# Graph layer on one core: destination values spread by TensorE, later weight loads, a last edge step on all 128 partitions

## What was changed

The broadcast loads of the destinations (`dst_row_i`, 256 KB a step) are gone. TensorE makes the same rows in PSUM, by a matmul of a destination column, broadcast, with the identity, and ScalarE copies them from there. The weights and the first node rows are issued when all parts of the fill have landed. The last edge step gathers and scatters on all 128 partitions: the partitions without edges have source index 0 and the dummy rows as destination.

```diff
-        dst_row_i = [sb(f"dst_row_i{k}", [P, ROWS], i32) for k in range(ER)]
+        ps_dst = ps_h[0:2]
...
         def load_edges(eng, s):
-            eng.dma_start(dst_row_i[k][0:parts, 0:parts * TILES],
-                          dst[first:first + parts * TILES].rearrange("(o n) -> o n", o=1).to_broadcast([parts, parts * TILES])).then_inc(edge_in[k], 16)
             eng.dma_start(attr[k][0:parts, :, :], edge_attr[first:first + parts * TILES, :].rearrange("(p j) f -> p j f", j=TILES)).then_inc(edge_in[k], 16)
...
             def load_indices():
+                sp.wait_ge(last_set, 1)
...
                 fill_table(part)
+            for r in range(FR):
+                sp.wait_ge(table_filled[r], 16 * len(range(r, FILL_PARTS, FR)))
             load_weights()
...
         def _(pool):
+            nc.gpsimd.memset(src_i[:, STEPS - 1, :], 0).then_inc(last_set, 1)
...
             def gather_x(s, j):
-                nc.gpsimd.indirect_dma_start(xs[k][0:parts, j, :], None, x,
-                                             bass.IndirectOffsetOnAxis(src_i[0:parts, s, j:j + 1], 0)).then_inc(gathered[k], 16)
+                nc.gpsimd.indirect_dma_start(xs[k][:, j, :], None, x,
+                                             bass.IndirectOffsetOnAxis(src_i[:, s, j:j + 1], 0)).then_inc(gathered[k], 16)
...
             def scatter_sums(s):
-                    nc.gpsimd.indirect_dma_start(table, bass.IndirectOffsetOnAxis(where_i[k][0:parts, j:j + 1], 0),
-                                                 sums[k][0:parts, j, :], None, compute_op=ALU.add).then_inc(scattered, 16)
+                    nc.gpsimd.indirect_dma_start(table, bass.IndirectOffsetOnAxis(where_i[k][:, j:j + 1], 0),
+                                                 sums[k][:, j, :], None, compute_op=ALU.add).then_inc(scattered, 16)
...
         # ScalarE
-                    act.wait_ge(edge_in[s % ER], 32 * (s // ER + 1))
+                    act.wait_ge(es_spread, s + 1)
-                    nc.scalar.activation(dst_row[0:parts, :, 0:parts],
-                                         dst_row_i[s % ER][0:parts, 0:parts * TILES].rearrange("p (q j) -> p j q", j=TILES), ACT.Copy).then_inc(es_row, 1)
+                    nc.scalar.activation(dst_row[0:parts, :, 0:parts], ps_dst[s % 2][0:parts, :].rearrange("p (j q) -> p j q", j=TILES)[:, :, 0:parts],
+                                         ACT.Copy).then_inc(es_row, 1)
                     if s + ER < STEPS:
-                        act.wait_ge(es_row, s + 1)
...
         # VectorE
+                    if s == STEPS - 1:
+                        nc.vector.tensor_copy(where_i[s % SR][:, :], dummy_row[:, :]).then_inc(es_rest, 1)
+                        dve.wait_ge(es_rest, 1)
...
         # TensorE
+                if stat is not None:
+                    s, parts = stat, parts_of(stat)
+                    if s == 0:
+                        pe.wait_ge(es_dst, 1)
+                        pe.wait_ge(ident_ready, 1)
+                    if s >= 2:
+                        pe.wait_ge(es_row, s - 1)
+                    for j in range(TILES):
+                        last_spread = nc.tensor.matmul(ps_dst[s % 2][0:parts, j * P:j * P + parts], dst_f[0:parts, s, j:j + 1].to_broadcast([parts, parts]),
+                                                       ident[0:parts, 0:parts], start=(j == 0), stop=(j == TILES - 1))
+                    last_spread.then_inc(es_spread, 1)
```

More of the change, by code:

```diff
@@ L200, in gnn_layer @@
         ps_cnt = [ps_g, ps_x]
+        ps_dst = ps_h[0:2]
         params_in, weights_in, consts_set, ident_ready, prep = sem("params_in"), sem("weights_in"), sem("consts_set"), sem("ident_ready"), sem("prep")
         bf1_folded, parts_ready, fill_ready, table_filled = sem("bf1_folded"), sem("parts_ready"), sem("fill_ready"), [sem(f"table_filled_{k}") for k in range(FR)]
-        index_in, edge_in, gathered = sem("index_in"), [sem(f"edge_in_{k}") for k in range(ER)], [sem(f"gathered_{k}") for k in range(GR)]
+        last_set, index_in, edge_in, gathered = sem("last_set"), sem("index_in"), [sem(f"edge_in_{k}") for k in range(ER)], [sem(f"gathered_{k}") for k in range(GR)]
         es_raw, es_mv, es_neg, es_u, es_raw2, es_mv2 = (sem(n) for n in ("es_raw", "es_mv", "es_neg", "es_u", "es_raw2", "es_mv2"))
@@ L209, in gnn_layer @@
         es_root, es_guess, es_half, es_off = (sem(n) for n in ("es_root", "es_guess", "es_half", "es_off"))
-        es_dst, es_row, es_same, es_dummy, es_cnt, es_move, es_where, es_sum, es_out = (sem(n) for n in ("es_dst", "es_row", "es_same", "es_dummy", "es_cnt", "es_move", "es_where", "es_sum", "es_out"))
+        es_rest, es_dst, es_spread, es_row, es_same, es_dummy, es_cnt, es_move, es_where, es_sum, es_out = (sem(n) for n in ("es_rest", "es_dst", "es_spread", "es_row", "es_same", "es_dummy", "es_cnt", "es_move", "es_where", "es_sum", "es_out"))
         scattered = sem("scattered")
@@ L360, in gather_x @@
             def gather_x(s, j):
-                k, parts = s % GR, parts_of(s)
+                k = s % GR
                 if s == 0 and j == 0:
@@ L367, in gather_x @@
                 nc.gpsimd.nop(nofuse=True)
-                nc.gpsimd.indirect_dma_start(xs[k][0:parts, j, :], None, x,
-                                             bass.IndirectOffsetOnAxis(src_i[0:parts, s, j:j + 1], 0)).then_inc(gathered[k], 16)
+                nc.gpsimd.indirect_dma_start(xs[k][:, j, :], None, x,
+                                             bass.IndirectOffsetOnAxis(src_i[:, s, j:j + 1], 0)).then_inc(gathered[k], 16)
             def scatter_sums(s):
-                k, parts = s % SR, parts_of(s)
+                k = s % SR
                 pool.wait_ge(es_where, s + 1)
@@ L666, in edge_period @@
                     last_raw.then_inc(es_raw2, 1)
-                    dve.wait_ge(edge_in[s % ER], 32 * (s // ER + 1))
+                    dve.wait_ge(edge_in[s % ER], 16 * (s // ER + 1))
                     if s >= 1:
```

## The computation

```python
h = relu(layernorm(x))                    # without gamma and beta
xn = layernorm(h, g1, b1)
msg = relu(xn[src] + edge_attr)           # one row of 128 for each edge
aggr = segment_sum(msg, dst, num_segments=N)
t = (1.0 + eps_gin) * xn + aggr
t = relu(t @ Wg1 + bg1) @ Wg2 + bg2
h2 = h + t
f = gelu(layernorm(h2, g2, b2) @ Wf1 + bf1) @ Wf2 + bf2
out = x + h2 + f
```

## The kernel as it stood

| what | before |
|---|---|
| time, median of 3 runs | 1302.58 us |
| profiled execution: its time / its span | 1302.67 / 1300.9 us |
| PE, DVE, ACT, POOL busy | 84%, 79%, 70%, 87% of the span |
| TensorE clock granted, mean | 0.911 of full speed |
| first scatter issued, last scatter landed | 105.17 us, 375.23 us |
| DMA rate from 20 to 90 us | 413 GB/s |

### Its profile

One profiled execution on the slowest core, in us unless ns is written; L12 is line 12 of the kernel. 1 busy time (PEld: TensorE's weight loads), 2 busy tenths in 40 slices (PEclk: granted clock), 3 DMA queues, 4 the chain that ended last, 5 costly groups with the idle time before them and its releaser, 6 DMA issues.

```text
span 1300.9 us, 25619 instructions
## 1 busy us (share of the span) xinstructions
PE 1087.0 (84%) x5468; PEld 841.3 (65%) x5468; DVE 1024.2 (79%) x5028; ACT 914.3 (70%) x1967; POOL 1128.7 (87%) x1192
## 2 busy tenths in 40 slices
PE   0788645245029999999999999999999999999998
PEld 0677645245016777777777777777777777777775
DVE  4999954345138898898989898988888898989882
ACT  2444422111018998989898999999998989898995
POOL 5765788787658999999999999999999999999995
PEclk9977885565558999999999999999999999999999
DMA  8996544333321222222222222222222222222220
GB/s 285 412 413 173 102 87 56 40 35 28 28 45 46 94 80 89 82 87 90 80 97 73 97 73 97 73 97 74 96 81 89 84 85 90 79 97 73 97 73 34
DMA packets 85984, 130.29 MB, mean 100 GB/s; under 512 B 20318, under 2 KB 34023, under 8 KB 85944
## 3 DMA queue, kind: packets, MB, share of 16 engines
q1 hardware_dynamic: 59212, 106.36, 23.8%
q0 software_dynamic: 20864, 12.85, 6.9%
q10 hardware_dynamic: 5868, 10.64, 2.7%
HBM read 71.47 MB, written 58.30 MB: 100 GB/s over the span
## 4 chain that ended last, share of the span: by engine, by line
PE 69%; POOL 11%; DVE 10%; issue 5%; DMA 4%; ACT 1%; SPq 0%; DVEq 0%; POOLq 0%; ACTq 0%
PE ps_h L881 21%; PE ps_y L896 13%; POOL aggregate_table L382 9%; PE ps_g L940 7%; PE ps_a L927 7%; PE ps_zy L863 7%; PE ps_y L891 4%; PE ps_y L893 4%; PE ps_y L892 3%; PE ps_x L863 3%; DMA aggregate_table<-sums,where_i 3%; PE ps_g L937 2%; DVE same L623 2%; DVE pre L651 1%; DVE ws L687 1%
## 5 line engine op out<-in xcount | busy, mean ns | idle before, releaser
L498 ACT ACTIVATE hT<-ps_h,bf_all 128x512 f32<-128x512 f32 x392 | 270.0, 689 | 7.3 <-PE ps_h L881 1.1
L398 POOL TENSOR_TENSOR hT_lo<-hT,hT_hi 128x512 fp32r<-128x512 f32 x196 | 246.3, 1276 | 3.3 <-ACT hT_hi L503 3.3
L382 POOL DMA_INDIRECT aggregate_table<-sums,where_i x100 | 166.1, 1661 | 61.0 <-issue 30.3
L430 POOL TENSOR_SCALAR xn<-x,r,nb 128x128 f32<-128x128 f32 x392 | 198.2, 518 | 19.8 <-POOL nb L424 19.8
L896 PE MATMUL ps_y<-hT,wf 128*128 128x512 f32 x392 | 200.4, 593 | 1.3 <-ACT hT L498 1.3
L415 POOL TENSOR_TENSOR r<-var,neg_half 128x8 f32<-128x8 f32 x98 | 162.6, 1659 | 26.1 <-DVE var L761 24.7
L881 PE MATMUL ps_h<-xT_hi,wf_hi 128*128 128x512 f32 x392 | 172.4, 440 | 0.6 <-DVE xT_lo L750 0.6
L817 DVE SCALAR_TENSOR_TENSOR z<-w,r,tab 128x128 f32<-128x128 f32 x392 | 123.9, 374 | 45.7 <-DMA tab<-aggregate_table 45.6
L881 PE MATMUL ps_h<-xT_lo,wf_hi 128*128 128x512 f32 x392 | 155.7, 397 | 0.0
L881 PE MATMUL ps_h<-xT_hi,wf_lo 128*128 128x512 f32 x392 | 155.0, 396 | 0.0
L503 ACT ACTIVATE hT_hi<-ps_h,bf_all 128x512 fp32r<-128x512 f32 x196 | 133.9, 683 | 0.0
(11 more groups left out here) (115 smaller groups left out, 2643.7 us busy)
## 6 DMA issues: line engine op xcount, KB each, us to landing
aggregate_table<-fill_rows SPq DMA_DIRECT2D x25, 1024.0 KB, 14.0
xn<-x_dram SPq DMA_DIRECT2D x98, 256.0 KB, 2.9
tab<-aggregate_table SPq DMA_DIRECT2D x98, 256.0 KB, 2.7
out_dram<-y SPq DMA_DIRECT2D x98, 256.0 KB, 2.0
dst_row_i<-dst_dram ACTq DMA_DIRECT2D x20, 256.0 KB, 3.7
attr<-edge_attr_dram ACTq DMA_DIRECT2D x20, 256.0 KB, 4.2
aggregate_table<-sums,where_i POOLq DMA_INDIRECT x100
dst_row_i<-dst_dram SPq DMA_DIRECT2D x4, 256.0 KB, 5.7
```

Source lines behind the costliest of these rows:

```text
L382: nc.gpsimd.indirect_dma_start(table, bass.IndirectOffsetOnAxis(where_i[k][0:parts, j:j + 1], 0), sums[k][0:parts, j, :], None, compute_op ...
L398: nc.gpsimd.tensor_tensor(hT_lo[:, c, :], hT[:, c, :], hT_hi[:, c, :].bitcast(f32), ALU.subtract).then_inc(n_gelu_lo, 1)
L430: last_xn2 = nc.gpsimd.tensor_scalar(xn2[g.slot(2)][:, j, :], x2[g.slot(2)][:, j, :], r3[:, j:j + 1], nb3[:, j:j + 1], ALU.mult, ALU.add)
L498: nc.scalar.activation(hT[:, c, :], ps_h[c % 3][:, :], ACT.Gelu, bias=bf1_all[:, c:c + 1]).then_inc(n_gelu, 1)
```

## On the chip

Run time went down by 1.7%.

| what | before | after |
|---|---|---|
| time, median | 1302.7 us | 1282.38 us (1281.07 to 1282.93, 4 runs) |
| ratio, 95% interval | | 0.9833 [0.982, 0.9845] |
| span of the profiled execution | 1300.9 us | 1281.2 us |
| first scatter issued | 105.17 us | 96.02 us |
| step 0: to the next step's first scatter | 12.47 us | 13.06 us |

The kernel became 1.67% faster. The four pieces of the edge chain add up to what the end moved: -9.15 + 0.59 - 4.64 - 6.87 = -20.07 us, beside -19.7 us of the span and -20.3 us of the medians. The node loop is as long as it was. So everything happened before it, on POOL's chain.

The account below looks back on a forecast made before the run. One serial chain on POOL (gather issues, then scatter steps) was taken to set the end until the node loop: 1302.6 - 10.5 - 2.5 - 6.8 - 1.5 = 1281 us, range 1275 to 1288.

Parts of the forecast that it names:

- What is saved on the chain moves the end one for one: POOL's 64 gather issues, 25 serial scatter steps, then the unchanged node loop: any shortening before that loop shifts the end equally.
- The fill is bound by bytes, and fourteen broadcast loads of 256 KB are worth 8.7 us of it: Table fill before the first scatter: limited by transfers at 413 GB/s; removing 3.6 MB of broadcasts takes out 8.7 us.
- Weights and node rows behind the fill help the start, and both together reach the floor near 94 us, where POOL has issued its 64 leading gathers: Start of the scatters: moving up to 1.7 MB (4 us) behind the fill, plus removing broadcasts, gives -10.5 us.
- Weights and node rows meet the first scatters about as before: First scatter steps: the moved loads now overlap them, about as they did before; no separate time was counted.
- The gathers of the last step, 1.72 us against 0.94, give 2.5 us for four: Last step's partial gathers on POOL: 1.72 us each against 0.94 for a full one; four give about -2.5 us.
- The last step gives 6.8 us: Last scatter step, first issue to landing: 15.7 us falls to the preceding step's 8.9, giving -6.8 us.
- With the broadcasts gone, late landings shrink by 1.5 us: Scatter steps in between: they stay at POOL's issue, 10.6 us each, but a few late landings may shrink, -1.5 us.
- TensorE's added matmuls stay hidden: Edge steps: 8 added instructions raise TensorE's 7.2 us a step to 8.6, under POOL's 10.6, so no time is added.
- The slow way that was feared: Edge steps: a falling granted clock stretches each to 13.7 us, scatters wait for sums, 1309 us; slower had chance 0.02.

## Afterwards

### Why the prediction was right, and where it missed

Predicted were 1281 us, between 1275 and 1288; measured were 1282.38 us. The main cause is a chain of scatters in series on POOL, whose start and whose last step the change shortened (the scatters of a step add its sums to the table, and wait for the step before; the first wait for the fill of the table): the first load of the table, which opens the node loop, came at 355.17 instead of 375.24 us, and the node loop stayed at 926 us. Two parts of the change made the gain. The spreading by TensorE alone, which takes the broadcast loads away, measured 1289.9 us (ratio 0.9903 [0.9886, 0.9919]); the last step on 128 partitions alone measured 1293.33 us (0.9934 [0.9917, 0.995]). The third part, weights and node rows behind the fill, measured 1304.75 us alone, slower (1.0018 [1.0008, 1.0028]). The kernel before took 1301.9 us beside these three.

- *What is saved on the chain moves the end one for one.* Right: the four pieces of the chain moved by -20.07 us, the span by -19.7.
- *The fill is bound by bytes, and fourteen broadcast loads of 256 KB are worth 8.7 us of it.* Right in kind and near in size. With the weights behind the fill in both kernels, the fill landed at 104.1 us with the broadcasts and at 95.1 without them, 9.0 us sooner. With most of the edge attributes left out of the changed kernel, 2.4 MB or 5.8 us at 413 GB/s, it landed 5.5 us sooner. With the weights at their old place in both kernels, the spreading alone brought it from 104.3 to 93.1 us, 11.2 us; the 2.5 us above the bytes are not explained.
- *Weights and node rows behind the fill help the start, and both together reach the floor near 94 us, where POOL has issued its 64 leading gathers.* This step failed. Moving them gave the fill 0.2 us at most where it was done alone. The floor exists (with those attributes left out the fill landed at 89.6 us, yet the first scatter issued only at 93.74, right behind the last gather), but the whole change missed it: its first scatter came at 96.02 us, while with the spreading alone it came at 94.03, and with the whole change but the weights put back at 94.37. The start gave 9.15 us, not 10.5. SP had issued the last part of the fill 0.8 to 1.3 us later in the whole change and in the change with the weights issued at 285 us than in these two, before the programs differ at that place; how much of the 2 us is that and how much is the move stays open.
- *Weights and node rows meet the first scatters about as before.* Missed too. Step 0, from its first scatter to the next step's, took 12.47 us before, 13.06 in the change, but 10.35 with the weights put back and 10.81 with them issued at 285 us. With the broadcasts gone, the old place let them go out from 80.6 to 94.7 us, nearly all ahead of the first scatter at 94.37. With most attributes left out, they went out behind the fill, but from 89.7 us, and step 0 took 10.56 us: what lengthens it, by these kernels, is loads still under way behind its last scatters, and not their place in the program.
- *The gathers of the last step, 1.72 us against 0.94, give 2.5 us for four.* Right by the outcome, though these two durations would give 3.1: one was the longest of its four, the other among the shortest of the full ones. In the trace the two steps that hold them fell from 11.98 and 11.35 to 10.77 and 10.20 us, 2.36 together.
- *The last step gives 6.8 us.* Right: 15.74 to 8.87 us, and 8.81 where it was changed alone.
- *With the broadcasts gone, late landings shrink by 1.5 us.* Not borne out. With the spreading alone steps 1 to 23 became 1.6 us longer (one issue of 3.55 us makes 2.0 of that); with the last step alone, broadcasts in place, they became 3.5 us shorter, 2.8 of it the gathers. The 1.1 us by which the whole change is below that is as small as what differs between single executions (237.2 to 239.9 us in the kernels with the new last step but without broadcasts).
- *TensorE's added matmuls stay hidden.* Right: they were busy 13.1 us in the first 110 us, eleven steps, 1.2 us a step, and no scatter came later for it. Steps 19 and 20 are 9.7 to 9.8 us in both kernels. The slow way that was feared, a falling clock that stretches each step, did not come: from 65 to 90 us the granted clock was 0.86 of full speed after and 0.73 before, and TensorE was busy 21.00 us with 149 matmuls, before 21.13 us with 122. In the changed trace the wait ahead of steps 19 and 20 carries the name of ScalarE's copy of the sums, 2.55 and 2.57 us, where it had that of the transfer before, 2.46 and 2.54; only the name changed.

The start fell short by 1.35 us and step 0 grew by 0.59. The middle, 4.64 us against 2.5 + 1.5, made up for some of it. That the sum came out within 1.4 us of the forecast is in part luck: these small misses ran against each other.

### What to carry to other kernels

Where one serial chain sets the end, price a change by its pieces on that chain, and look for the floor that the next holder of the chain sets: with most of the edge attributes left out the fill ended 5.5 us sooner, and the first scatter came only 2.3 us sooner. Loads with hundreds of microseconds of slack still cost time if they fall on a chain that waits for the landing of each small transfer: they made the first scatter step 13.06 us instead of 10.35. Put back to their old place in the changed kernel, before the fill had landed, the kernel took 1279.78 us instead of 1282.38; the traces show the gain, the times alone don't separate the two. Issued in the middle of the chain they gained nothing (1282.16 us). An indirect transfer on few partitions can cost more than one on all 128: padding 53 partitions to 128 was worth 8.6 us. No other number was tried, so whether 64 would have done is open.

### What the runs showed of the hardware

An indirect scatter of 512 B rows over 53 partitions made 864 packets, against 144 over 128 partitions, and its issue took POOL 2.73 us instead of 1.55; a gather's took 1.59 to 1.72 us instead of 0.98 to 1.13. The rows were not cut: each of the 53 went as one packet of 512 B, with 15 packets of 8 B beside it. A gather over 53 partitions shows the layout plainly. Six packets of 4096 B and one of 2560 B hold its 53 rows, and beside them stand fifteen times six packets of 32 B and one of 20 B, 4 B for each row; a gather over 128 partitions is 16 packets of 4096 B, 8 rows each, and 16 of 4 B. The Trainium skill (DMA: Bandwidth & Descriptors, section Why a DMA increments its semaphore by 16 and not by 1) says that a transfer is spread over the largest number of engines, up to 16, that divides its partitions, which for 53 is one, with an exception for some direct copies. The trace agrees for these indirect transfers: the sizes fit one engine with all the rows and fifteen with small packets only. Of the 512 B packets of the 53-partition scatters at most 4 were in flight at once, against up to 27 with 128 partitions, and they took 15.9 us together in a window of 15.7 us. The queue's share of 16.7% counts the small packets too. That the cost of the issue comes from the number of packets is likely and was not tested by itself.

Small indirect scatters land later while bulk loads are under way: step 0's took 3.3 to 4.0 us from issue to landing with the weights and node rows issued at 285 us, and 3.7 to 6.5 us with them issued from 95.1 us on.

ScalarE's copy of the destination row took 0.59 us from PSUM in float32, where it had taken 1.12 us from SBUF in int32; it is off the chain, so this gave nothing. The order in which it reads changed with them, so which of the three made the difference is not shown.
